# A shared expert in split fp32r terms, spread beside the routing and between the experts of a mixture

### Which function is being tuned?

```python
logits = x @ gate_w.T                                   # T x 32
# the 3 best of 8 groups of 4 experts are kept, the others' logits become 0
probs = softmax(masked logits); topk_w, topk_idx = top_k(probs, 6); topk_w *= 16
# pos: how many earlier picks of the same expert there are; pos < 48 is seated
xb = rows gathered by (expert, pos)                     # 32 x 48 x 256
g, u = split(einsum('ech,ehf->ecf', xb, w_gate_up))     # f = 2 x 176
yb = einsum('eci,eih->ech', silu(g) * u, w_down)
out = sum over a token's picks of topk_w * yb
gs, us = split(x @ ws_gate_up)                          # 2 x 352, padded to 2 x 384
out = out + silu(gs) * us @ ws_down
```

### Which lines change?

The stages become one. First the 32 tiles are normalised, turned and scored. The shared expert then works on quads of four tiles: an upper item is 12 split matmuls of 512 columns (6 for the gate, 6 for up), a lower item is 9 of 256 columns; both use high and low fp32r parts in three terms. Of its 56 items 24 are interleaved with VectorE's routing steps, two at each call of `until`, and 32 are put one per expert between the experts' own work. Each item brings splits and products on ScalarE and VectorE. The places are counted by matmuls that add up in PSUM, the fields of the table are read by TensorE in place and are filled by GpSimd and ScalarE. The experts' loop is written out; `find` uses part of the bank into which the rows are turned, and the upper and the output bank are single. The sums in HBM begin as zeros, and `sums_stage` adds them to `x_rows` at the end.

```diff
@@ first_routing_stage, first_experts_stage and the old first_mixture are removed @@
+def shared_order():
+
+    items = []
+    for q in range(QUADS):
+        items += [("up", 3 * q)]
+        if q:
+            items += [("down", 4 * (q - 1) + t) for t in range(4)]
+        items += [("up", 3 * q + 1), ("up", 3 * q + 2)]
+    return items + [("down", 4 * (QUADS - 1) + t) for t in range(4)]
+
+
...
+def three_terms(a, b):
+
+    return (a[0], b[0]), (a[0], b[1]), (a[1], b[0])
...
+def first_mixture(core):
...
+    C, F = CAP1, HALF1
+    ITEMS = shared_order()
+    EARLY = ITEMS.index(("up", 3 * EARLY_QUADS1)) if EARLY_QUADS1 < QUADS else len(ITEMS)
+    with Stage(core, "m1") as s:
...
+        ps_a, ps_b, ps_c, ps_g = [ps(f"ps_{x}", [P, 512]) for x in "abcg"]
+        ps_u = [ps(f"ps_u{v}", [P, 512]) for v in two]
+        ps_y = [ps(f"ps_y{v}", [P, 512]) for v in two]
+        ps_turn = [ps_a[:, 0:E], ps_c[:, 0:E]]
+        ps_logits = [ps_b[:, 0:4 * n], ps_y[0][:, 0:4 * n]]
+        ps_pos = [ps_b, ps_c]
+        ps_xe = ps_a[:, 0:KT * C].rearrange("p (k c) -> p k c", k=KT)
+        ps_table = ps_a[0:C, 256:256 + FIELDS]
+        ps_up = ps_b[0:F, 0:4 * C].rearrange("p (w f c) -> p w f c", w=2, f=2)
+        ps_out = ps_c[0:C, 0:E]
+
...
+            sp.dma_start(gate[:, :, :], d["s1_gate"].rearrange("(k p) n -> p k n", p=P)).then_inc(gate_loaded, 16)
+            sp.dma_start(gu_raw[:, :, :], d["s1_w_gu"].rearrange("(k p) n -> p k n", p=P)).then_inc(w_loaded, 16)
+            sp.dma_start(down_raw[:, :, :], d["s1_w_down"].rearrange("(k p) n -> p k n", p=P)).then_inc(w_loaded, 16)
...
+            pool.dma_start(x_sums.rearrange("t p e -> p t e"), zeros[:, :, :].to_broadcast([P, TILES + 1, E]))\
+                .then_inc(cleared, 16)
+            pool.dma_start(rows_in[TILES, :, :], zeros[:, 0, :]).then_inc(cleared, 16)
...
+            def shared(i):
+                kind, m = ITEMS[i]
+                if kind == "up":
+                    q, f = divmod(m, FT)
+                    pe.wait_ge(xq_ready, q + 1)
+                    for which, (bank, filled) in enumerate(((ps_g, g_filled), (ps_u[m % 2], u_filled))):
+                        wait(pe, (silu_ready, prod_ready)[which], m - which)
+                        cols = slice(which * HP + f * P, which * HP + f * P + P)
+                        for k in range(KT):
+                            for j, (x, w) in enumerate(three_terms(xq[q % 2], (gu_hi, gu_lo))):
+                                mm = pe.matmul(bank[:, :], w[:, k, cols], x[:, k, :], start=(k == 0 and j == 0),
+                                               stop=(k == 1 and j == 2))
+                        mm.then_inc(filled, 1)
+                else:
+                    q, t = divmod(m, 4)
+                    pe.wait_ge(hid_ready, FT * q + FT)
+                    wait(pe, y_added, m - 1)
+                    for f in range(FT):
+                        for j, (h, w) in enumerate(three_terms(hid, (down_hi, down_lo))):
+                            mm = pe.matmul(ps_y[m % 2][:, 0:E], h[:, f, P * t:P * t + P], w[:, f, :],
+                                           start=(f == 0 and j == 0), stop=(f == FT - 1 and j == 2))
+                    mm.then_inc(y_filled, 1)
...
+            def count():
+                pe.wait_ge(picked_ready, 1)
+                pe.wait_ge(logits_kept, TILES // 4)
+                for half in two:
+                    bank = ps_pos[half]
+                    own = picked[:, 16 * half:16 * half + 16, :].rearrange("p t e -> p (t e)")
+                    pe.matmul(bank[:, :], before[:, :], own, start=True, stop=False)
+                    last = 16 * half + 15
+                    for t in range(last):
+                        to = max(t + 1, 16 * half)
+                        mm = pe.matmul(bank[:, (to - 16 * half) * n:].rearrange("p (t e) -> p t e", e=n), everyone[:, :],
+                                       picked[:, t:t + 1, :].to_broadcast([P, last + 1 - to, n]),
+                                       start=False, stop=(t == last - 1))
+                    mm.then_inc(counted, 1)
+
...
+            def find(e):
+                if e == 0:
+                    pe.wait_ge(fields_ready, 3)
+                    pe.wait_ge(part_ready, 4)
+                pe.wait_ge(onehot_ready, e + 1)
+                wait(pe, table_read, e)
+                wait(pe, xe_ready, e - 1)
+                for t in range(TILES):
+                    mm = pe.matmul(ps_table, onehot[e % 2][:, t, :], fields[:, e, t, :], start=(t == 0), stop=(t == TILES - 1))
+                mm.then_inc(table_filled, 1)
...
+            def turn_taken(e):
+                pe.wait_ge(gathered[e % 2], 16 * (e // 2) + 16)
+                wait(pe, xe_ready, e)
+                pe.wait_ge(table_read, min(e + 2, n))
+                for k in range(KT):
+                    mm = pe.transpose(ps_xe[:, k, :], taken[e % 2][:, k * P:(k + 1) * P], core.ident[0:C, 0:C])
+                mm.then_inc(e_turned, 1)
...
+                wait(pe, hidden_ready, e)
...
+                wait(pe, out_ready, e)
...
+            turn(0)
+            for t in range(TILES):
+                if t + 1 < TILES:
+                    turn(t + 1)
+                score(t)
+            pe.wait_ge(w_ready, 2)
+            for i in range(EARLY):
+                shared(i)
+            count()
+            find(0)
+            for e in range(n):
+                if e + 1 < n:
+                    find(e + 1)
+                for i in range(*late_items(EARLY, len(ITEMS), e)):
+                    shared(i)
+                turn_taken(e)
+                if e:
+                    down(e - 1)
+                up(e)
...
+            def split_x(q):
+                act.wait_ge(kept, 4 * q + 4)
+                wait(act, u_filled, FT * (q - 1))
+                act.activation(xq[q % 2][0][:, :, :], xT[:, :, QUAD * q:QUAD * q + QUAD], ACT.Copy).then_inc(xq_hi_ready, 1)
...
+                    act.activation(act_g[m % 2][:, :], ps_g[:, :], ACT.Silu).then_inc(silu_ready, 1)
...
+            for e in range(n):
+                act.wait_ge(e_turned, e + 1)
+                wait(act, e_filled_up, e - 1)
+                act.activation(xe[e % 2][:, :, :], ps_xe, ACT.Copy).then_inc(xe_ready, 1)
+                for i in range(*late_items(EARLY, len(ITEMS), e)):
+                    shared(i)
+                act.wait_ge(e_filled_up, e + 1)
+                wait(act, hidden_ready, e - 1)
+                act.activation(gated[e % 2][:, :, :], ps_up[:, 0, :, :], ACT.Silu).then_inc(gated_ready, 1)
...
+            def low_x(q):
+                dve.wait_ge(xq_hi_ready, q + 1)
+                hi, lo = xq[q % 2]
+                dve.tensor_tensor(lo[:, :, :], xT[:, :, QUAD * q:QUAD * q + QUAD], hi[:, :, :].bitcast(F32), ALU.subtract)\
+                   .then_inc(xq_ready, 1)
+
+            def low_hidden(m):
+                dve.wait_ge(hid_hi_ready, m + 1)
+                f = m % FT
+                dve.tensor_tensor(hid[1][:, f, :], prod[m % 2][:, :], hid[0][:, f, :].bitcast(F32), ALU.subtract).then_inc(hid_ready, 1)
+
+            def shared(i):
+                kind, m = ITEMS[i]
+                if kind == "up":
+                    if m:
+                        low_hidden(m - 1)
+                    if m % FT == 1 and m // FT + 1 < QUADS:
+                        low_x(m // FT + 1)
+                    dve.wait_ge(u_filled, m + 1)
+                    dve.wait_ge(silu_ready, m + 1)
+                    dve.tensor_tensor(prod[m % 2][:, :], ps_u[m % 2][:, :], act_g[m % 2][:, :], ALU.mult).then_inc(prod_ready, 1)
+                    if m == FT * QUADS - 1:
+                        low_hidden(m)
+                else:
+                    dve.wait_ge(y_filled, m + 1)
+                    dve.tensor_tensor(core.x[:, m, :], ps_y[m % 2][:, 0:E], core.x[:, m, :], ALU.add)\
+                       .then_inc(y_added, 1)
+
...
@@ the routing steps on VectorE, with calls between them; of these two are shown @@
                                    lower[:, :, :].unsqueeze(1).to_broadcast([P, TILES, G, G]), ALU.mult))
             step(dve.tensor_tensor(above[:, :, :, :], above[:, :, :, :], level[:, :, :, :], ALU.add))
             step(dve.tensor_reduce(rank[:, :, :], above[:, :, :, :], AX.X, ALU.add))
+            until(1)
             step(dve.tensor_scalar(keep[:, :, :], rank[:, :, :], float(TOP_GROUPS), None, ALU.is_lt))
...
+            def seat(e):
+                wait(dve, table_filled, e - 1)
+                dve.tensor_tensor(onehot[e % 2][:, :, :], place[:, :, e:e + 1].to_broadcast([P, TILES, C]),
+                                  slot_ids[:, :].unsqueeze(1).to_broadcast([P, TILES, C]), ALU.is_equal).then_inc(onehot_ready, 1)
...
+            def read_table(e):
+                dve.wait_ge(table_filled, e + 1)
+                wait(dve, added, 16 * (e - 3))
```

(255 more changed lines are left out.)

271 lines of the change are left out of this document (112 added, 159 removed).

### Where does the old version spend its time?

One profiled execution on the slowest core, in us unless ns is written; L12 is line 12 of the kernel. 1 busy time (PEld: TensorE's weight loads), 2 busy tenths in 40 slices (PEclk: granted clock), 3 DMA queues, 4 the chain that ended last, 5 costly groups with the idle time before them and its releaser, 6 DMA issues. The chain is left out here.

```text
span 3950.1 us, 77798 instructions
## 1 busy us (share of the span) xinstructions
PE 3260.7 (83%) x25877; PEld 2451.1 (62%) x25878; DVE 2400.2 (61%) x3925; ACT 1702.3 (43%) x3268; POOL 1353.3 (34%) x2364
## 2 busy tenths in 40 slices
PE   5888688888879199499999999999889898879394
PEld 3556455555559177377777777777755555559384
DVE  6888567777733744577767776676656666643222
ACT  2344255555521011366666666666534444431020
POOL 1222233333300044233333333333266767730313
PEclk8877698898889555699999999999989999979797
DMA  1000022222210133400000000000022222220144
GB/s 55 0 0 0 24 54 59 60 62 58 60 41 29 59 91 97 139 1 0 0 0 0 0 0 0 0 0 0 3 58 60 60 60 60 60 91 29 51 134 133
DMA packets 145042, 166.62 MB, mean 42 GB/s; under 512 B 32434, under 2 KB 109886, under 8 KB 144944
## 3 DMA queue, kind: packets, MB, share of 16 engines
q1 hardware_dynamic: 136224, 145.53, 12.8%
q0 software_dynamic: 8720, 19.81, 1.8%
HBM read 67.05 MB, written 27.00 MB: 24 GB/s over the span
## 5 line engine op out<-in xcount | busy, mean ns | idle before, releaser
L1130 POOL TENSOR_SCALAR_AFFINE_SELECT e_pT<-e_pT 128x128 f32<-128x128 f32 (+1 forms) x1024 | 326.2, 355 | 182.4 <-ACT e_pT L1037 169.6
L2012 PE MATMUL d_ps_chunk<-d_w_hi,d_x_hi 128*128 128x512 f32 x768 | 359.9, 469 | 10.3 <-DVE d_w_lo L2239 5.8
L1037 ACT ACTIVATE b_pT<-b_ps_sT 128x1024 f32<-128x1024 f32 x256 | 262.0, 1024 | 212.6 <-PE b_ps_sT L935 212.6
L2211 POOL TENSOR_SCALAR d_ms<-d_ss 128x4 f32<-128x4 f32 x256 | 72.9, 285 | 776.9 <-DVE d_ss L2271 776.6
L2271 DVE TENSOR_REDUCE d_ss<-d_sq 128x4 f32<-128x512 f32 x256 | 174.8, 683 | 269.4 <-ACT d_sq L2138 269.3
L1037 ACT ACTIVATE e_pT<-e_ps_sT 128x768 f32<-128x768 f32 x256 | 207.4, 810 | 261.2 <-PE e_ps_sT L935 261.2
L1208 DVE TENSOR_REDUCE b_mx<-b_ps_scores 128x4 fp32r<-128x1024 f32 x256 | 302.7, 1219 | 16.0 <-PE b_ps_scores L917 11.8
L2012 PE MATMUL d_ps_chunk<-d_w_hi,d_x_lo 128*128 128x512 f32 x768 | 305.7, 398 | 0.0
L1208 DVE TENSOR_REDUCE e_mx<-e_ps_scores 128x4 fp32r<-128x768 f32 x256 | 239.7, 955 | 106.1 <-PE e_ps_scores L917 98.5
L2012 PE MATMUL d_ps_chunk<-d_w_lo,d_x_hi 128*128 128x512 f32 x768 | 302.8, 394 | 0.0
L2213 POOL TENSOR_TENSOR d_rr<-d_ms,d_power 128x4 f32<-128x4 f32 x256 | 260.8, 1019 | 21.3
(11 more groups left out here) (314 smaller groups left out, 8332.7 us busy)
## 6 DMA issues: line engine op xcount, KB each, us to landing
b_qk<-b_parts SPq DMA_DIRECT2D x384, 64.0 KB, 2.1
e_qk<-e_parts SPq DMA_DIRECT2D x384, 64.0 KB, 2.1
e_w_gu<-in_moe_w_gu SPq DMA_DIRECT2D x32, 352.0 KB
moe_rows<-s_rows SPq DMA_DIRECT2D x64, 128.0 KB, 2.0
d_w_raw<-in_L1a_w_qkv SPq DMA_DIRECT2D x12, 512.0 KB, 9.0
e_w_gu<-in_moe_w_gu SPq DMA_DIRECT2D x8, 768.0 KB
e_w_down<-in_moe_w_down SPq DMA_DIRECT2D x32, 176.0 KB
x_rows<-in_x SPq DMA_DIRECT2D x8, 512.0 KB, 7.4
```

Source lines behind the costliest of these rows:

```text
L1037: act.activation(pT[j % 2][:, 2 * duo:2 * duo + 2, :], ps_sT[:, :, 0:2 * KW], ACT.Exp, scale=X_SCALE).then_inc(exp_ready, 1)
L1130: cut = pool.affine_select(cols, cols, [[0, 2], [step, count]], ALU.is_ge, 0.0, base=64 if (half, first) == (0, 0) else 0, channel_multipl ...
L2012: mm = pe.matmul(ps_chunk[c % 2][:, :], x[:, k, :], w[:, k, cols], start=(i == 0), stop=(i == len(terms) - 1))
```

### How long did it take before?

| | |
|---|---|
| median of 3 runs | 3961.59 us (3952.47 to 3963.97) |
| profiled execution, its own time | 3951.74 us |
| its span | 3950.1 us |
| busy: TensorE | 3260.7 us, 83% |
| busy: VectorE | 2400.2 us, 61% |
| busy: ScalarE | 1702.3 us, 43% |
| busy: GpSimd | 1353.3 us, 34% |
| granted TensorE clock, mean | 0.87 |

### Faster or slower?

New time over old: 0.9868, so faster.

The changed kernel takes 3903.67 us (3892.75 to 3919.91, three runs) where the kernel before takes 3961.59: the ratio is 0.9868, with a 95% interval of 0.9843 to 0.9892. The profiled execution took 3903.67 us.

The account below looks back on a forecast made before the run. Three successive stages were taken as bounds: TensorE in the shared expert (154 us), VectorE in routing (98), TensorE at the lower clock in the experts (196). Terms -119 + 44 = -75 us gave 3890 us, range 3835 to 3955.

Parts of the forecast that it names:

- The three terms of the sum: Shared expert, routing and experts: a gain of 119 us ahead of the experts, a loss of 44 in them, sum -75.
- the gain ahead of the experts: Shared expert and routing before the experts: 154 + 98 us becomes 133, a gain of 119.
- the loss in them: Experts with shared items between them: 7.5 us x 32 = 240 us against 196, a loss of 44.
- The routing with the copies of the fields behind it: Routing chain on VectorE: about 52 us survive, upper items add 26, counting and waits about 20: 98 us, as before.
- the logits: Ahead of the routing: 32 tiles of transposes and logits, about 1.1 us each, 35 us.
- The step that failed: Experts with single banks: VectorE's 2.7 us per expert and about 1 us of hops no longer hide.
- The price of 0.23 us for a split matmul: Shared expert on TensorE: 0.23 us per 512-column split matmul, half for 256 columns; 288 of each, 99 us.
- The way to a slower time: Experts' clock stays lower: 20 x 8.9 + 12 x 12.2 = 324 us, routing 15 longer, near 3986 us; slower, chance 0.09.

### Why was the prediction right, and where it was not?

**The main cause.** The kernel became faster, 3903.67 us for 3961.59, because half of the shared expert (32 of its 56 pieces of work, here called items) runs between the experts, where it costs next to nothing. With that half moved beside the routing, all else the same, the mixture took 519.4 us in place of 437.4 and the kernel 3975.33 us, slower than before the change. The same 32 items lengthen the routing by 66.8 us (81.4 to 148.2), but shorten the experts stage by 15.1 (262.8 to 247.7).

**How they cost so little.** Two things give their time back. They fill gaps: an expert's rows are turned in the PSUM bank in which the table of the next expert lies, and without the items TensorE waits 57.0 us for VectorE to read that table, with them 9.0. And they lift the granted clock of the stage from 0.50 to 0.72: the experts' own matmuls, summed by group, shrink from 204 us to 157. Giving the table its own bank removes that wait and parts the two: the stage then takes 224.4 us without the items and 237.3 with them, so they cost 12.9 us. The clock is 0.50 without them, though the wait is gone, and 0.74 with them. TensorE is only 27.9 us busier there (197.9 to 225.8), though the items themselves keep it 81 us busy; the clock gives most of the rest back. With the table in its own bank the place of the 32 items is worth 480.2 - 426.3 = 53.9 us of the mixture; the other 28.1 of the 82.0 above come with the table's shared bank, whose wait they hide.

**The direction and the size.** 3890 us was predicted, in a range of 3835 to 3955; the kernel took 3903.67. The three terms of the sum were not all right, and that the total came so near is partly luck: the gain ahead of the experts was 25.8 us smaller than reckoned, the loss in them 17.1 smaller, and 11.0 us at the end were not in the sum.

**The gain ahead of the experts.** The stage of the shared expert and the routing, 154 + 98 us, were to become 35 us of logits and a routing of 98, a gain of 119. Measured from the start of the mixture to the first expert's table, 243.1 became 149.9, a gain of 93.2. The routing with the copies of the fields behind it held: 81.4 + 15.1 = 96.5 us for 98. The term that was mis-sized is the logits: 53.4 us for 35. A tile took 1.17 us, close to the 1.1 assumed, but TensorE first waited 10.1 us for normalised tiles, 7.1 of them within this stretch, and then 5.5 and 2.2 more. With GpSimd's fills and clearing moved behind the logits these took 42.1 us; the routing then took 5.4 us longer, and the kernel, at 3899.58 us, was no faster.

**The loss in the experts.** Reckoned were 7.5 us per expert, 240 us for the stage against 196, a loss of 44. The stage took 247.7 us, or 7.7 per expert, so the size was nearly right. The loss was 26.9, since the kernel before needs 220.8 us between the same bounds: 196 was a window that left out both ends. The clock was expected to rise part of the time, and it did. The step that failed is that the reading of the upper and output banks, the one-hot and the table reading no longer hide. That chain exists: without items between the experts the period is 8.12 us, where 8.9 was reckoned at the lower level (the parts named for it, 2.7 + 1 + 1.94 + 2.8, add up to 8.4), and the stage shrinks by 38.4 us once the table has its own bank. In the changed kernel the shared items hide it; only 9.0 us of waiting were left, and the own bank gave 10.4. Nor was the table one of a pair before: it had one bank then too, but shared it with nothing.

**What the sum left out.** VectorE now adds the sums at the end, in eight additions of 1.22 us: the tail grew by 11.0 us.

**What was thought cheaper.** The price of 0.23 us for a split matmul was right at the upper level, but the terms are not why the kernel is faster. With one fp32 matmul per product, in the same places, the kernel took 3882.3 us, a ratio to the kernel before of 0.9823 (0.9785 to 0.9862), against 0.9868 (0.9843 to 0.9892) with the terms. And with the terms, but everything in sequence, logits and shared expert took 163.8 us where the kernel before needs 158.7, and the kernel took 3991.03 us, slower than before.

**The way to a slower time.** It was to be a clock that stays at its lower level through the experts with the items in place, at 12.2 us for an expert with twelve wide matmuls and 8.9 for the others. The clock rose, so no run shows that case. Its price stays open too: 12.2 leaves 3.3 us for the twelve, 0.28 each, where the changed kernel starts one every 0.43 us at that level, and the nine narrow matmuls of a lower item were put at nothing; how much of either would hide in the waits was not measured.

### What carries over to other kernels?

Before moving work, ask what the host stage's engine is doing: here a stage in which TensorE had gaps and ran at the lower clock took in 32 items for 12.9 us, with the table's bank apart, while beside the routing the same items paid their whole price, 66.8 us for 58.6 of TensorE's time. A wait that sharing a PSUM bank brings may be hidden by such work, and comes back when it is moved away: an own bank was worth 10.4 us with the items and 38.4 without. Price a stage between bounds that include its first and last instructions, and count what a stage's end has to do anew.

### What was not expected of the hardware?

- More TensorE work in the items went with a faster experts stage. With single fp32 matmuls the items kept TensorE busy for 88.6 us, the granted clock was 0.87 and the stage 229.8 us; with three split terms it was 84.8 us, 0.72 and 247.7. Why the one lifts the clock further than the other was not tried.
- ScalarE's copy of 1024 numbers per partition into the fields, bf16 places in a transposed order, 192 places from one number to the next, took 4.75 us, while a copy of as many numbers to consecutive fp32 places took 1.05; VectorE's copy into the same fields took 2.45 in the kernel before. Two such copies are most of the 15.1 us ahead of the first expert.
- One normalised tile took VectorE 4.67 us where 0.41 is the median, while a memset of 3.52 us ran on GpSimd. With GpSimd's work moved behind the logits, a VectorE cast of 128 numbers per partition took 7.56 us where it had taken 0.16, beside GpSimd's casts of 7.23 and ended with them, while the clearing by DMA ran on for some 4 us.
